# Two sets of expert tiles, the first of them beside the pipeline's last iterations, and router weights from tanh

## What was changed

Images 0 to 11 form the first set of lists and images 12 to 15 the second, each with a table of its own: 31 and 15 tiles, 46 in all. Iteration 18 from its fifth step on and each step of iterations 19 to 21 also hold one tile step, 27 in all; the other 19 follow after the pipeline. Hidden products use one bank each (`pOA`, `pSA`), the second product `pM`, the turn back `pTB`. The first set's six groups are loaded after tile step 36 and joined by VectorE at steps 39 to 44; the second set's two groups after all tiles. The 32 matmuls that TensorE ran while waiting for the first gather are gone. The weights are 0.5 -+ 0.5 tanh(d/2) in place of exp, sum, reciprocal and product.

```diff
-NT = (TOPK * NTOK - E) // TS + E
+SPLIT = 12
+def most_tiles(images):
+
+    return (TOPK * TOK * images - E) // TS + E
+SET_TILES = (most_tiles(SPLIT), most_tiles(B - SPLIT))
+SET_FIRST = (0, SET_TILES[0])
+NT = sum(SET_TILES)
...
-GATHER_AWAKE = 32
+IN_STEPS = 27
+JOIN_FIRST = 36
+JOIN_LAG = 3
+BESIDE = {18: (5, 6, 7), 19: range(8), 20: range(8), 21: range(8)}
...
+def beside(i, n):
+    if n not in BESIDE.get(i, ()):
+        return []
+    return [sum(len(BESIDE[j]) for j in BESIDE if j < i) + list(BESIDE[i]).index(n)]
...
 # SyncE: gathers
+                if L is not None and K is not None and K.j == SPLIT:
+                    sp.wait_ge(t_drow, 1)
+                    lists_landed(sp, 0)
+                    for t in range(XB):
+                        gather(t)
...
+                    for t in beside(i, n):
+                        if XB <= t + XB - 2 < SET_TILES[0]:
+                            gather(t + XB - 2)
...
+            for t in range(IN_STEPS + XB - 2, NT):
+                if t == SET_FIRST[1]:
+                    sp.wait_ge(t_drow, 2)
+                    lists_landed(sp, 1)
+                gather(t)
+                if t == JOIN_FIRST + XB - 2:
+                    first_choices(0)
+            results(0)
+            first_choices(1)
+            results(1)
 # GpSimd: rows out, three steps behind
+                    for t in beside(i, n):
+                        if t >= 3:
+                            rows_depart(t - 3)
 # ScalarE
-                        a.activation(rexp[:, :, :], rdel[:, :, :], ACT.Exp).then_inc(q_exp, 1)
+                        a.activation(rhalf[:, :, :], rdel[:, :, :], ACT.Tanh, scale=0.5).then_inc(q_tanh, 1)
...
+                    for t in beside(i, n):
+                        tile(t)
...
+            for t in range(IN_STEPS, NT + 1):
+                tile(t)
+                if t == JOIN_FIRST:
+                    second_choices(0)
+            second_choices(1)
 # VectorE
+            def gated(t):
+                v.wait_ge(e_h2, t + 1)
+                v.wait_ge(e_sil, t + 1)
+                wait(v, e_y, t - 1)
+                for c in range(2):
+                    last = v.scalar_tensor_tensor(act[:, t % 2, c, :], pSA[:, c * TS:(c + 1) * TS],
...
+            def tile(t):
+                if t + 1 < NT:
+                    tokens(t + 1)
+                if 0 <= t - 2:
+                    rows_out(t - 2)
+                if t < NT:
+                    gated(t)
+                if 0 <= t - 2:
+                    weighted(t - 2)
...
+                    if K is not None and K.j == SPLIT - 1 and n < 7:
+                        table(0, n)
+                    if K is not None and K.j == SPLIT and n == 1:
+                        use_of_tiles(0)
...
+            for t in range(IN_STEPS, NT + 2):
+                tile(t)
+                if JOIN_FIRST + JOIN_LAG <= t < JOIN_FIRST + JOIN_LAG + len(SET_GROUPS[0]):
+                    join(t - JOIN_FIRST - JOIN_LAG)
+            for g in SET_GROUPS[1]:
+                join(g)
 # TensorE
+            def tile_hidden(t):
...
+                    pe.wait_ge(e_w, t + 1)
+                    pe.wait_ge(e_x, t + 1)
+                    wait(pe, e_sil, t)
+                    hidden(t, 0, pOA, e_h1)
+                    wait(pe, e_gat, t)
+                    hidden(t, 2, pSA, e_h2)
+            def tile_rest(t):
+                if t + 1 < NT:
+                    turn_tokens(t + 1)
+                if 0 <= t - 1 < NT:
+                    projected(t - 1)
+                if 0 <= t - 2:
+                    turn_rows(t - 2)
...
-                    hidden(t, 0, (pSA, pSB)[t % 2], e_h1)
-                    wait(pe, e_gat, t - 1)
-                    hidden(t, 2, (pTA, pTB)[t % 2], e_h2)
```

More of the change, by code:

```diff
@@ L208, in hybrid_kernel @@
         fw = sb("fw", [128, E, WT])
-        sb("room", [128, 4 * NCH * TOK + 2 * NWIN * H0 * D0 - E * WT])
+        xt2 = sb("xt2", [128, XB, NS, ROW])
+        sb("room", [128, 4 * NCH * TOK + 2 * NWIN * H0 * D0 - E * WT - XB * NS * ROW])
         wvs = q0[:, 0, 0:2, :].rearrange("p a b -> p (a b)")
         w1s = q0[:, 1, 0:2, :].rearrange("p a b -> p (a b)")[:, 0:W1COLS]
+        xs = sb("xs", [C, 2, TS])
+        sil = sb("sil", [128, 2, 2, TS])
+        act = sb("act", [128, 2, 2, TS])
+        yt = sb("yt", [128, 2, TS])
+        yo = sb("yo", [128, YB, NS, C])
+        dst = sb("dst", [128, YB, NS], u32)
+        dsf = sb("dsf", [128, NS])
+        total = sb("total", [128, E])
+        cnt = sb("cnt", [128, E])
+        over = sb("over", [128, E, MAXT])
+        tiles_e = sb("tiles_e", [128, E])
+        sums_e = sb("sums_e", [128, E, E])
+        ends_e = sb("ends_e", [128, E])
+        past = sb("past", [128, SET_TILES[0], E])
+        pastn = sb("pastn", [128, SET_TILES[0], E])
+        of_e = sb("of_e", [128, NT])
+        begun = sb("begun", [128, NT])
+        within = sb("within", [128, NT])
+        first_row = sb("first_row", [128, NT])
+        own = sb("own", [128, SET_TILES[0], E])
+        ownn = sb("ownn", [128, SET_TILES[0], E])
+        left = sb("left", [128, NT])
+        valid = sb("valid", [128, NT, NS])
+        unused = sb("unused", [128, NT, NS])
+        t_row = sb("t_row", [128, NT], mybir.dt.int32)
+        t_exp = sb("t_exp", [128, NT], mybir.dt.int32)
         attention = ctx.enter_context(ExitStack())
@@ L234, in hybrid_kernel, with sm, ss @@
         xnl = sa_("xnl", [C, 2, TOK], f32r)
-        o0 = sa_("o0", [128, NCH, TOK])
+        mixing = attention.enter_context(ExitStack())
+        def sm(name, shape, dt=f32):
+            return mixing.enter_context(nc.sbuf_tensor(name, shape, dt))
+        o0 = sm("o0", [128, NCH, TOK])
         w0s = o0[:, :, :].rearrange("p a b -> p (a b)")
[L237 to L249, removed]
+        xt = sm("xt", [128, 2, 2, C])
+        t1 = sm("t1", [128, 2, C])
+        t1h = sm("t1h", [C, TOK], f32r)
+        t1l = sm("t1l", [C, TOK], f32r)
+        qst1 = sm("qst1", [128, PIECES, TOK], f32r)
+        kst1 = sm("kst1", [128, PIECES, TOK], f32r)
+        mixing.close()
+        ws = sa_("ws", [128, STG, WT])
+        sa_("room2", [128, (NCH + 5 + 2 * PIECES) * TOK - STG * WT])
+        scoring = attention.enter_context(ExitStack())
+        def ss(name, shape, dt=f32):
+            return scoring.enter_context(nc.sbuf_tensor(name, shape, dt))
+        q1 = ss("q1", [128, 2, NPAIR, TOK], f32r)
+        kbd1 = [ss(f"kbd1_{p}", [128, NPAIR, 2, TOK], f32r) for p in range(2)]
+        v1 = ss("v1", [128, 2, 2, H1, PAD1])
+        pa = ss("pa", [128, AU, 8, WIN])
+        scoring.close()
+        yc = sa_("yc", [128, 2, NGRP, GRP])
+        sa_("room3", [128, 3 * NPAIR * 2 * TOK + 2 * 2 * H1 * PAD1 + AU * 8 * WIN - 2 * NGRP * GRP])
         mxa = sa_("mxa", [128, 2, 8])
@@ L260, in hybrid_kernel @@
         attention.close()
[L261 to L290, removed]
         slots = nc.dram_tensor("slots", (NULL_ROW + TS, ROW), f32).ap()
@@ L343, in hybrid_kernel @@
         y_dma = [sem(f"y_dma{n}") for n in range(YB)]
-        y_in = [sem(f"y_in{n}") for n in range(NGRP // 2)]
+        y_in = [sem(f"y_in{n}") for n in range(1 + (B - SPLIT) * TOK // GRP)]
         o_dma = sem("o_dma")
@@ L370, in pipeline, with rows_landed, lists_landed, loaded @@
             for i in range(-2, B + 6):
-                iteration(*peeled(i))
+                iteration(i, *peeled(i))
                 if after is not None:
                     after(i)
-        def rows_landed(eng):
+        def rows_landed(eng, s):
             for b in range(YB):
-                eng.wait_ge(y_dma[b], 16 * NS * ((NT - 1 - b) // YB + 1))
+                eng.wait_ge(y_dma[b], 16 * NS * len(range(b, SET_FIRST[s] + SET_TILES[s], YB)))
+        def lists_landed(eng, s):
+            for p in range(RBUFS):
+                eng.wait_ge(slot_dma[p], 4 * 16 * len(range(p, (SPLIT, B)[s], RBUFS)))
+        SET_GROUPS = (range(0, SPLIT * TOK // GRP), range(SPLIT * TOK // GRP, NGRP))
+        def loaded(g):
+            return (0, 32 * len(SET_GROUPS[0])) if g in SET_GROUPS[0] else (g - len(SET_GROUPS[0]) + 1, 32)
+        def joined(eng, g):
+            if g in SET_GROUPS[0]:
+                eng.wait_ge(o_odd, g + 1)
+            elif g % 2:
+                eng.wait_ge(o_odd, len(SET_GROUPS[0]) + sum(k % 2 for k in range(len(SET_GROUPS[0]), g + 1)))
+            else:
+                eng.wait_ge(o_even, sum(1 - k % 2 for k in range(len(SET_GROUPS[0]), g + 1)))
+        def slots_cleared(J):
+            return J.half * 16 + (16, 32)[J.par == 0]
         def projection(J, use):
@@ L430, in _, with gather, iteration @@
             sp.dma_start(iota[:, :], iota_d).then_inc(d_f, 16)
-            def iteration(X, G, A, M, Bm, T, R, L, K):
+            def gather(t):
+                if t >= XB:
+                    sp.wait_ge(y_w, t - XB + 1)
+                row = sp.value_load(t_row[0:1, t:t + 1], min_val=0, max_val=NULL_ROW)
```

(186 more changed lines are left out.)

334 lines of the change are left out of this document (145 added, 189 removed).

## The computation

```python
logits = (jnp.einsum('btd,ed->bte', x, router_w) + router_b) / temp
topk_val, topk_idx = jax.lax.top_k(logits, TOP_K)
weights = jax.nn.softmax(topk_val, axis=-1)
...
h = jnp.einsum('btd,efd->btef', x, fc1_w) + fc1_b
h1, h2 = jnp.split(h, 2, axis=-1)
a = jax.nn.silu(h1) * h2
y = jnp.einsum('bteh,edh->bted', a, fc2_w) + fc2_b
out = jnp.einsum('bted,bte->btd', y, cw)
...
t = t + _L1_ffn_ref(_ln_t(t), ...)
```

## Baseline

| What | us |
|---|---|
| timed, median of 3 | 684.71 (683.31 to 685.89) |
| span of the profiled execution | 677.4 |
| TensorE (PE) busy | 575.4 (85%) |
| VectorE (DVE) busy | 442.8 (65%) |
| ScalarE (ACT) busy | 409.8 (60%) |
| GpSimd (POOL) busy | 397.2 (59%) |

### Its profile

One profiled execution on the slowest core, in us unless ns is written; L12 is line 12 of the kernel. 1 busy time (PEld: TensorE's weight loads), 2 busy tenths in 40 slices (PEclk: granted clock), 3 DMA queues, 4 the chain that ended last, 5 costly groups with the idle time before them and its releaser, 6 DMA issues.

```text
span 677.4 us, 18134 instructions
## 1 busy us (share of the span) xinstructions
PE 575.4 (85%) x6364; PEld 472.0 (70%) x6364; DVE 442.8 (65%) x1325; ACT 409.8 (60%) x915; POOL 397.2 (59%) x506
## 2 busy tenths in 40 slices
PE   3888889999889999999898899898937999999900
PEld 2766668777777777777777787676726788888800
DVE  4535677868778788788687787864333565656615
ACT  2455687787677787787776766553300666666600
POOL 5657754555547677677676665652464266666643
PEclk9579999999999999999999999999977999999965
DMA  7400422321412423323224233217211232323247
GB/s 206 150 20 2 118 52 75 123 56 73 126 39 102 111 64 112 96 69 122 77 77 127 53 100 111 63 50 219 64 43 57 55 91 84 91 85 91 68 157 243
DMA packets 54510, 63.07 MB, mean 93 GB/s; under 512 B 12978, under 2 KB 47794, under 8 KB 53906
## 3 DMA queue, kind: packets, MB, share of 16 engines
q1 hardware_dynamic: 48294, 49.59, 25.3%
q0 software_dynamic: 4544, 9.38, 4.1%
q10 hardware_dynamic: 1584, 2.95, 1.2%
HBM read 35.74 MB, written 28.64 MB: 95 GB/s over the span
## 4 chain that ended last, share of the span: by engine, by line
PE 39%; DVE 17%; issue 16%; POOL 14%; ACT 7%; DMA 5%; SPq 1%; ACTq 0%; DVEq 0%; POOLq 0%
POOL slots L552 4%; PE pOA L1330 3%; PE pTA L1452 3%; PE pSA L1452 3%; POOL pa L622 2%; PE pSB L1452 2%; PE pSA L1278 2%; PE pTB L1452 2%; DVE mxb L985 2%; PE pOA L1463 2%; PE pOB L1463 2%; DMA q<-qst 2%; DVE mxa L1024 2%; ACT ptb L753 2%; PE pTB L1289 2%
## 5 line engine op out<-in xcount | busy, mean ns | idle before, releaser
L622 POOL TENSOR_TENSOR pa<-pa,mxa 128x512 f32<-128x512 f32 x64 | 66.8, 1044 | 81.7 <-DVE mxa L1024 81.5
L666 POOL DMA_INDIRECT ysl<-yo,dst x78 | 75.7, 970 | 58.1 <-DVE yo L1168 41.5
L753 ACT ACTIVATE ptb<-pTB 128x512 f32<-128x512 f32 x128 | 76.7, 599 | 46.6 <-PE pTB L1289 46.4
L630 POOL TENSOR_TENSOR pa<-pa,rca 128x512 f32<-128x512 f32 x64 | 66.9, 1046 | 58.9 <-DVE rca L1044 57.3
L1034 DVE TENSOR_REDUCE sma<-pa 128x8 f32<-128x512 f32 x64 | 43.8, 684 | 54.2 <-ACT pa L749 54.2
L552 POOL DMA_INDIRECT slots<-rec,slot x64 | 64.9, 1014 | 15.8 <-issue 13.9
L781 ACT ACTIVATE pta<-pTA 128x512 f32<-128x512 f32 x64 | 39.0, 609 | 36.0 <-PE pTA L1371 35.0
L985 DVE TENSOR_REDUCE mxb<-pSB 128x2 fp32r<-128x512 f32 x64 | 43.7, 683 | 20.6 <-PE pSB L1254 20.5
L749 ACT ACTIVATE pa<-pa 128x512 f32<-128x512 f32 x64 | 40.5, 632 | 26.2 <-POOL pa L622 26.2
L1289 PE MATMUL pTB<-q,kbd 100*128 100x256 f32 x256 | 54.6, 295 | 0.8 <-ACT ptb L753 0.8
L1142 DVE COPY xs<-pG 128x256 f32<-128x256 f32 x39 | 16.6, 425 | 53.5 <-PE pG L1445 53.5
(11 more groups left out here) (231 smaller groups left out, 1717.6 us busy)
## 6 DMA issues: line engine op xcount, KB each, us to landing
slots<-sel_dram SPq DMA_DIRECT2D x16, 1040.0 KB
kbd<-kst SPq DMA_DIRECT2D x128, 48.0 KB, 2.1
q<-qst SPq DMA_DIRECT2D x64, 96.0 KB, 2.2
xt<-slots SPq DMA_DIRECT2D x39, 130.0 KB, 2.2
xch<-x_ch_dram SPq DMA_DIRECT2D x4, 512.0 KB, 6.9
xt<-x_tok_dram SPq DMA_DIRECT2D x16, 128.0 KB, 2.3
xch<-t SPq DMA_DIRECT2D x16, 128.0 KB, 5.6
fw<-f_dram SPq DMA_DIRECT2D x1, 2048.0 KB, 9.1
```

The source lines that it names most:

```text
L622: pool.tensor_tensor(pa[:, u, :, :], pa[:, u, :, :], mxa[:, u % 2, :].unsqueeze(2).to_broadcast([128, 8, WIN]), ALU.subtract).then_inc(sa_ ...
L630: pool.tensor_tensor(pa[:, u, :, :], pa[:, u, :, :], rca[:, b, :].unsqueeze(2).to_broadcast([128, 8, WIN]), ALU.mult).then_inc(sa_nrm, 1)
L666: pool.indirect_dma_start(ysl, bass.IndirectOffsetOnAxis(ap=dst[:, t % YB, n:n + 1], axis=0), yo[:, t % YB, n, :], None).then_inc(y_dma[t ...
L753: a.activation(ptb[:, h % PTBUFS, :, :], pTB[:, :].rearrange("p (a b) -> p a b", a=2), ACT.Exp).then_inc(st_exp, 1)
```

## A guess before measuring

It took TensorE's tile pace as the bound, GpSimd nearly level. From 487.5 us, start, tiles, drain, the kept 9.10 us, last stretch, joins and banks made 181 us against 189.9: 9 us less, 675 us, range 664 to 686.

## Timing with the edit

New time over old: 0.9929, so faster.

The changed kernel takes 677.38 us (median of 20 executions, 671.03 to 686.29) against 681.41 us for the kernel before (20 executions), a ratio of 0.9929 with a 95% interval of 0.9905 to 0.9953: faster by about 4.8 us. The ratio goes by the executions in the faster state (two of the changed kernel's, 681.19 and 686.29 us, are in the slower one), so it says a little more than the 4.0 us between the two medians. The forecast was 675 us, 9 us less than before.

A forecast was written before the change was run, and what follows sets the result against it.

The forecast's parts named there:

- First tile: After iteration 18's fifth step, at 487.5 us in the old profile: about 2 us until the first tile starts.
- 46 tiles at 3.08 us: Tile stretch on TensorE: 46 tiles at the old kernel's 120.3/39 = 3.08 us each, 142 us in all.
- 0.1 us each for single banks: Hidden products in one bank each: a tile's hidden product waits for the last gated product, adding 4 us over all tiles.
- The feared chain through one bank: Tile stretch: the single-bank chain closes at 3.5 us a tile, not 3.1; 18 us more, about 694 us; slower had 0.11.
- The drain's own work, up to 9 us: Last images leaving the pipeline, 487.5 to 511.3 us before the change: their own TensorE work adds up to 9 us.
- GpSimd nearly level with TensorE: Tiles beside the pipeline, per iteration: GpSimd's row and record scatters some 25 us against eight tiles of 3.08 us.
- Early joins at 3 us of VectorE's time: Joining twelve images' rows before the end costs perhaps 3 us on VectorE.
- The 9.10 us after the last hidden matmuls: Between the last hidden matmuls and the last stretch: these 9.10 us stay as before.
- The last stretch, 24.3 us to 12: End of the kernel, without matmuls: 24.30 us shrink to an estimated 12, as two groups of eight are left.

## Review

### Why the prediction was right on the time, and where its steps missed

The main cause of the result is the overlap: the first tile starts 34.4 us earlier than before, 28.6 of them because tiles run beside the pipeline's last iterations. With the rest of the change kept and the tiles put back behind the pipeline, with the filler matmuls, the kernel took 696.53 us, 2.05% slower than the kernel before where the change is 0.71% faster. The prediction said so, and the direction and the range (664 to 686 us, measured 677.38) held. The gain was half of the 9 us forecast. That the sum came near is in part luck, twice over: missed terms offset each other, and 675 us was counted from 684.71 us, the median of three executions, where twenty give 681.41 and 9 us less would be 672.4.

- **First tile.** Forecast some 2 us after iteration 18's fifth step. It came 15.97 us after ScalarE's eviction of `t2f` in iteration 17; that eviction stood at 473.35 us before, so on the old kernel's time line the first tile starts at 489.3 us, 1.8 us after the step at 487.5. Right.
- **46 tiles at 3.08 us, and 0.1 us each for single banks.** The feared chain through one bank didn't bind: an undisturbed tile takes 3.03 us, as with two banks; the 3.08 came from dividing the whole stretch, with its slow start and its end, by 39. The term of 4 us for the banks was nothing, and seven more tiles cost about 21 us (7 x 3.03). The way to the other side that the prediction named, 3.5 us a tile, wasn't near.
- **The drain's own work, up to 9 us.** It was at most 5.4 us, the load of SiLU's table included.
- **GpSimd nearly level with TensorE.** As an average that was right, and the sum therefore gave it no price. That is a step that failed: GpSimd writes up to four record scatters in a row, and three row buffers don't bridge them. TensorE waited 4.2 us; with six buffers it waited 0.0, and the kernel took 673.94 us (ratio 0.9863, its interval overlapping that of the change). An average that is level says nothing of a burst.
- **Early joins at 3 us of VectorE's time.** They cost 7.0 us, and not for VectorE's work, as tiles with a join beside them kept their 3.03 us. ScalarE issued six loads ahead of a SiLU, and a gather issued after SyncE's six loads landed after 8.70 us rather than about 2.2. With the loads five tiles later no gather waited. Whether that gather waited in its queue or for DMA engines that were 0.89 to 1.05 busy is not shown.
- **The 9.10 us after the last hidden matmuls.** They stayed, as forecast: from the end of the last hidden product to the loads of the last rows it is 11.06 us before and 11.48 after.
- **The last stretch, 24.3 us to 12.** It went to 15.32. Two groups still take 4.5 us to land (660.18 to 664.66), and the last store's way to the end stays some 7 us, for two groups as for eight. With all sums put back to the end the kernel took 677.34 us, the same as the changed one: what the early joins save at the end they cost in the tiles.
- **Tanh.** The prediction gave it no price. Among the tiles it has one: with exp put back, the profile shows four more table loads of 1.28 us, TensorE waits 7.2 us for SiLU where it waited 2.9 (and 2.2 us for row buffers where it waited 4.2), and from iteration 17 to the end the kernel takes 4.1 us more. What tanh is worth to the whole kernel is not shown: that profile had reached iteration 17 4.0 us earlier, and over all executions it took 677.91 us, ratio 0.9964 (0.9921 to 1.0007) to the kernel before, against 0.9929 (0.9905 to 0.9953). The Trainium skill, "ScalarE: Activation LUTs", section "Table sets: the hidden batching unit", says that tables are loaded as sets and lists tanh in exp's set and in sigmoid's. The trace agrees with tanh among exps without a load, and it shows none between tanh and SiLU either. The Trainium skill, "ScalarE: Activation LUTs", section "What ACT_TABLE_LOAD costs", gives about 1,283 ns for the load itself; the traces show 1.28 us.

By term, the forecast asked about 4 us too much for the banks, 2 for the tiles (3.08 for 3.03) and 4 for the drain, and about 4 too little for the row buffers, 4 for the joins and 3 for the last stretch. The waits were the larger error in kind, as none of them shows in a sum of busy times.

What stays open: whether the early joins bring anything at all (0.6 us in one pair of traces), how the net of later loads stands (675.35 us, ratio 0.9886, 0.9816 to 0.9955), and whether the change costs time ahead of iteration 17, which its profile reached 4.35 us later than the one before.

### What to carry to other kernels

When a serial stage is laid over the drain of another, price it by the pace of its slowest engine and then walk each of the other engines' programs for bursts: buffers must bridge the longest run of foreign work, not its average. A bulk load put early to shorten the end goes behind the small transfers that pace the loop, if what then waits for it at the end costs less; otherwise the end's gain is paid back in the loop. Where functions come to stand side by side on ScalarE, count the table loads that the overlap adds.

### What the runs showed of the hardware

**A short wait can cost more than itself.** Iterations in the middle of the pipeline take 26.2 us undisturbed, but single ones took up to 27.8 us in the profile before and 29.4 us in the changed kernel's. In the latter (from 193.61 to 223.00) the timeline has this row of TensorE, its wait in brackets; behind it stand windows of 3 us (length, busy time of PE, PEld, DVE, ACT and POOL, granted clock, DMA share, GB/s):

```profile
201.03 0.50 PE L1469 MATMUL pSB<-kbd,q 96*128 96x512 f32 x1 [1.35 <-DMA q<-qst]
```

```profile
200.00:203.00 3.00, 1.97 (x65) 1.73 (x65) 0.80 (x2) 1.23 (x4) 2.53 (x5) 0.78 0.45 80
203.00:206.00 3.00, 2.86 (x24) 2.48 (x16) 1.96 (x4) 1.57 (x3) 0.73 (x1) 0.50 0.50 97
206.00:209.00 3.00, 3.00 (x24) 2.62 (x24) 1.36 (x2) 2.51 (x6) 1.49 (x3) 0.58 0.54 154
```

After a wait of 1.35 us for a DMA the granted clock is 0.50, which is 1.2 GHz, for several us, with TensorE busy nearly all the while. In the profile before, the same matmul waits 1.00 us for the same transfer at 199.54 us, the granted clock stays at 1.00 from 199 to 208 us, and that iteration takes 27.26 us instead of 29.39; a wait of 1.02 us at 385.58 is followed by clocks of 0.76 and 0.90 in the next two windows of 5 us. In the seven profiles of this case this iteration takes 26.99 to 30.46 us, so such dips are part of what sets one execution apart from another. Of the 4.35 us between the two profiles at iteration 17, this iteration makes 2.1, a later one with such a wait 1.5 (27.80 and 29.28 us), and 1.75 lie ahead of ScalarE's first eviction of `t2f` (138.67 and 140.42 us); the other iterations take some of it back. Whether chance or the change put the dips there, one profile of each kernel doesn't tell.

**Two engines on one sum were slower than one.** The kernel before gave half of the sums of row pairs to GpSimd. Its sums by GpSimd and by VectorE (ns min/median/max):

```profile
L670 POOL TENSOR_TENSOR yc<-yc x4: 1637/1643/1645, 659.3 to 668.1; 128x512 f32<-128x512 f32 x4
L1191 DVE TENSOR_TENSOR yc<-yc x4: 1634/1635/1635, 659.9 to 668.6; 128x512 f32<-128x512 f32 x4
```

The changed kernel's by VectorE:

```profile
L1135 DVE TENSOR_TENSOR yc<-yc x7: 691/693/693, 632.1 to 667.3; 128x512 f32<-128x512 f32 x7
```

VectorE's sum takes 0.69 us when GpSimd doesn't sum and 1.64 us beside it, so VectorE alone would do both in 1.38 us. The loads aren't the cause: with all sums put back to the end of the changed kernel, with the DMA engines 0.81 busy, VectorE's sums of row pairs still take 0.69 us. In the kernel before, VectorE's first such sum starts at 659.90 and ends at 661.54, 0.55 us after GpSimd's sum has ended. The Trainium skill, "SBUF — State Buffer", section "SBUF: two separate sides", says that the two engines share a pair of ports under an exclusive lock, held for a whole instruction; a VectorE operation with two inputs in SBUF takes it against GpSimd operations that read SBUF. The trace agrees, with the 0.69 and 1.64 us. GpSimd's row scatters, too, take 1.40 us instead of 0.96 in the tile steps with a join (642.50 against 644.21); no run took that apart.
